# Entering the cross attention by another order of steps, with the keys and values of units 1 to 4 projected while the first context is on its way

**Profile.** The page is one execution under the profiler, slowest core; times in us unless marked ns, Lnnn a source line. Parts: engine busy times, 40 slices in busy tenths (PEclk is TensorE's granted clock), DMA queues, the critical chain, the costliest instruction groups (busy, mean ns, idle before and its releaser), DMA issues. The chain is left out here.

```text
span 1036.4 us, 20838 instructions
## 1 busy us (share of the span) xinstructions
PE 791.3 (76%) x6660; PEld 596.2 (58%) x6692; DVE 704.5 (68%) x1595; ACT 470.8 (45%) x898; POOL 416.1 (40%) x657
## 2 busy tenths in 40 slices
PE   4999999999999377999999999999610000009994
PEld 2676677677666255777777777777510000009884
DVE  4888888788878345878888878877348860007773
ACT  3755565565554144666566666565201100004441
POOL 5311221231120262544555544533122127756775
PEclk9999999999999778999999999999755555559998
DMA  5700000000000363100000100000020001123331
GB/s 134 144 22 11 10 20 10 10 10 20 0 1 2 82 104 70 42 22 22 21 20 22 38 20 20 10 1 2 1 97 0 0 16 55 53 63 90 102 102 41
DMA packets 49574, 39.17 MB, mean 38 GB/s; under 512 B 7778, under 2 KB 42980, under 8 KB 49264
## 3 DMA queue, kind: packets, MB, share of 16 engines
q1 hardware_dynamic: 44912, 29.83, 12.5%
q0 software_dynamic: 4320, 8.53, 2.5%
q10 hardware_dynamic: 288, 0.13, 0.0%
HBM read 20.69 MB, written 13.78 MB: 33 GB/s over the span
## 5 line engine op out<-in xcount | busy, mean ns | idle before, releaser
L790 DVE TENSOR_REDUCE self_mx<-self_sc 128x16 f32<-128x1024 f32 x64 | 78.4, 1224 | 30.6 <-PE self_sc L437 30.1
L347 POOL TENSOR_SCALAR kx<-self_kt,gmask,bkg 128x512 f32<-128x512 f32 x32 | 24.3, 768 | 172.4 <-ACT self_kt L644 172.4
L692 ACT ACTIVATE cross_pts<-cross_pt 128x512 f32<-128x512 f32 x128 | 69.1, 589 | 51.4 <-PE cross_pt L452 51.4
L1011 PE MATMUL bank<-consts,e_xn 128*128 128x128 f32 x71 | 20.4, 288 | 93.6 <-DVE e_xn L1178 93.5
L790 DVE TENSOR_REDUCE cross_mx<-cross_sc 128x16 f32<-128x1024 f32 x64 | 78.4, 1224 | 15.9 <-PE cross_sc L437 12.0
L692 ACT ACTIVATE self_pts<-self_pt 128x512 f32<-128x512 f32 x128 | 68.9, 590 | 42.8 <-PE self_pt L452 42.4
L1178 DVE TENSOR_SCALAR e_xn<-row 128x128 f32<-128x128 f32 x71 | 26.2, 369 | 87.6 <-DMA row<-sorted_rows 87.1
L797 DVE TENSOR_TENSOR self_sh<-self_sc,self_mx 128x1024 f32<-128x1024 f32 x64 | 78.4, 1225 | 6.9
L971 POOL DMA_INDIRECT out_dram<-orow,row x71 | 69.9, 985 | 32.0 <-DVE orow L1185 18.2
L797 DVE TENSOR_TENSOR cross_sh<-cross_sc,cross_mx 128x1024 f32<-128x1024 f32 x64 | 78.2, 1222 | 4.7
L966 POOL DMA_INDIRECT sorted_rows<-rows,slots x64 | 61.8, 965 | 47.4 <-DVE slots L1165 28.2
(11 more groups left out here) (208 smaller groups left out, 1951.8 us busy)
## 6 DMA issues: line engine op xcount, KB each, us to landing
sorted_rows<-pad SPq DMA_DIRECT2D x1, 4686.0 KB, 23.5
row<-sorted_rows SPq DMA_DIRECT2D x71, 66.0 KB, 1.9
self_xin<-x_tiles_dram SPq DMA_DIRECT2D x16, 256.0 KB, 2.9
cross_xin<-x_rows_dram SPq DMA_DIRECT2D x16, 256.0 KB, 2.9
cross_ct<-ctx_turned_dram SPq DMA_DIRECT2D x16, 256.0 KB, 2.7
ctxt<-ctx SPq DMA_DIRECT2D x62, 64.0 KB, 2.4
w<-w_dram SPq DMA_DIRECT2D x2, 1024.0 KB, 6.0
out_dram<-orow,row POOLq DMA_INDIRECT x71, 2.3
```

Of the source, the lines that this page charges most:

```text
L347: nc.gpsimd.tensor_scalar(m.kx[:, fu, :, g, :], kt[:, :].rearrange("p (b k) -> p b k", b=UB), m.gmask[:, g:g + 1], m.bkg[:, n_att, g:g + 1 ...
L692: nc.scalar.activation(pts[:, c % 2, jj, :, :], pt[:, jj, :, :], ACT.Exp).then_inc(exp_ready, 1)
L790: nc.vector.tensor_reduce(mx[:, c % 2, :], scores_of(c), AX.X, ALU.max).then_inc(max_ready, 1)
L1011: nc.tensor.transpose(px[n % 2], xn[:, n % 2, :], m.ident[:, :]).then_inc(xt_ready, 1)
```

**Timings so far.**

| what | value |
| --- | --- |
| time, median of 3 | 1038.46 us (1038.27 to 1039.24) |
| the profiled execution's own time | 1038.28 us |
| its span | 1036.4 us |
| TensorE matmul busy | 791.3 us (76%) |
| VectorE busy | 704.5 us (68%) |
| ScalarE busy | 470.8 us (45%) |
| GpSimd busy | 416.1 us (40%) |
| granted TensorE clock, mean | 0.882 |

**Task.**

```python
x = x + attn(layernorm(x))            # Q, K, V, time bias, softmax, context (transposed), Wo
x = x + xattn(layernorm(x), ctx_1024) # q from x; k, v from ctx_1024; mask; softmax; wo
x = x + ffn(layernorm(x))             # 8 experts, token picked by top-k of each expert, gelu
```

**Change tried.** The ctx of units 0 to 4 is loaded during the self attention into a new buffer `m.early`. The lead-in steps of the cross block are written out by hand: context pieces are issued before x; k and v of units 0 to 4 are projected before the first y is needed, k copied back over `m.early`, v with its bias into `m.vc`; the first x is normalized by VectorE, and half of the first q spread by it. In units 0 to 3 neither k nor v is projected; GpSimd and ScalarE spread k from `m.early`, and GpSimd copies v from `m.vc` into its layout instead of VectorE. The mask table takes the place of a table of the self attention.

```diff
+EARLY = 4
-            maskb = s.sb(pre + "maskb", [P, 2 * G * T], BF16)
+            maskb = m.tab[:, 0, :]
         def units(eng, unit):
-            if cross:
-                unit(-2, 0)
-            unit(-1, 1)
+            if not cross:
+                unit(-1, 1)
...
@@ sync, load(i, u)
+                    if known(i) and i <= EARLY:
+                        return
                     wait(sp, v_done, i - 1)
                     sp.dma_start(ct[:, u, :], ...)
...
+            if cross:
+                turn_context(sp, 0, (0, 1), head_moved[0])
             load(0, 0)
-            if cross:
-                turn_context(sp, 0, (0, 1), head_moved[0])
             load(1, 1)
...
+                for i in range(EARLY + 1):
+                    sp.dma_start(m.early[:, i, :], a["ctx_turned"][i]).then_inc(m.early_loaded, 16)
+            if cross:
+                load(4, 0)
+                load(5, 1)
+            with sp.Fori(3 if cross else 2, UNITS // 2) as k:
...
@@ gpsimd, spread_k(f, fu)
+                if expanded_early(f):
+                    wait_apart(pool, k_ready_by_pool, by_pool * (f + 1))
+                    wait_apart(pool, out_ready, UB // 2 * (f - 1))
+                    for b in range(2):
+                        r = slice(64 * b, 64 * b + 64)
+                        nc.gpsimd.tensor_copy(m.vb[r, fu, :, :, b, :, 0:HD], m.vc[r, f - 1, :]...).then_inc(v_expanded, 1)
...
@@ gpsimd, lead-in of the cross block
+                move_ctx(0)
+                bias_x(0, 0)
                 spread_k(0, 0)
+                pool.wait_ge(moments_ready, UT)
+                nc.gpsimd.tensor_scalar(veps[:, :], moments[:, :, 1], EPS, None, ALU.add).then_inc(rstd0_ready, 1)
+                pool.wait_ge(rstd0_ready, 1)
+                nc.gpsimd.tensor_tensor(rstd[:, :], veps[:, :], m.minus_half[:, :], ALU.pow).then_inc(rstd0_ready, 1)
+                move_ctx(1)
+                bias_x(1, 1)
+                bias_x1(0, 0)
+                normalize_x(1, 1)
+                bias_x1(1, 1)
...
@@ tensor
+            def project_early(f):
+                banks = [sc[(f - 1) % 2][:, jj, :, :, :].rearrange("p g b k -> p (g b k)") for jj in range(2)]
+                wait(pe, k_copied, f - 1 if f > 2 else 0)
+                wait(pe, v_kept, f - 2)
+                nc.tensor.matmul(banks[0], wk, keys_in(f, 0), start=True, stop=True).then_inc(k_done, 1)
+                for t in range(UT):
+                    last = nc.tensor.matmul(banks[1][:, P * t:P * t + P], keys_in(f, 0)[:, P * t:P * t + P], wv, start=True, stop=True)
+                last.then_inc(v_done, 1)
...
-                pe.wait_ge(c_loaded[0], 16)
+                pe.wait_ge(m.early_loaded, 16 * (EARLY + 1))
                 project_k(0, 0, 0)
                 project_v(0, 0)
+                project_early(1)
+                project_early(2)
+                pe.wait_ge(v_ready, 2)
+                project_y(0, job)
+                project_early(3)
+                project_early(4)
+                pe.wait_ge(k_copied, 1)
+                pe.wait_ge(xn_ready, UT)
+                turn_tiles(turned_bank(0), xn, xt_ready)
+                project_y(1, pv[:, :, :].rearrange("p g n -> p (g n)"))
+                pe.wait_ge(x1_ready, 1)
+                project_q(0)
...
-                if c == (2 if cross else 3) and live(f, UNITS) and not (cross and known(f) and f == 0):
+                if c == (2 if cross else 3) and live(f, UNITS) and not expanded_early(f):
                     project_v(f, fu)
...
@@ scalar, lead-in of the cross block
                 copy_k(0)
+                copy_early(1)
+                copy_early(2)
                 spread_k(0, 0, range(G))
+                copy_early(3)
+                copy_early(4)
+                copy_x(0)
+                spread_q(0, 0, (0, 1))
...
@@ vector, lead-in of the cross block
                 spread_v(0, 0)
+                keep_v(1)
+                keep_v(2)
+                add_y(0, job[:, :])
+                measure_first(0)
+                keep_v(3)
+                normalize_first()
+                keep_v(4)
+                add_y(1, pv[:, :, :].rearrange("p g n -> p (g n)"))
+                spread_first_q()
+                measure_first(1)
```

More of the change, by code:

```diff
@@ L196, in attention @@
             c_loaded = [sem(f"c_loaded{u}") for u in range(2)]
+            v_kept, v_expanded, q0_by_dve, rstd0_ready = (sem(n) for n in ("v_kept", "v_expanded", "q0_by_dve", "rstd0_ready"))
             y_copied, y_ready, x_biased, x1_ready, x1_biased = (sem(n) for n in ("y_copied", "y_ready", "x_biased", "x1_ready", "x1_biased"))
@@ L251, in turn_context, with keys_in, expanded_early, v_by_dve @@
                 eng.dma_start(m.ctxt[:, i, q, :], m.ctx[rows:rows + 16, i % (H // 2), :, :]).then_inc(moved, 16)
-        def keys_in(fu):
-            return ct[:, fu, :] if cross else xnt[:, :]
+        def keys_in(f, fu):
+            if not cross:
+                return xnt[:, :]
+            return m.early[:, f, :] if known(f) and f <= EARLY else ct[:, fu, :]
+        def expanded_early(f):
+            return cross and known(f) and 0 < f <= EARLY
+        def v_by_dve(f):
+            if not cross or (known(f) and f == 0):
+                return 2 * (f + 1)
+            return 2 * (f + 1 - EARLY)
+        def keys_of(f):
+            return m.early[:, f, :] if expanded_early(f) else kt[:, :]
         def units(eng, unit):
-            if cross:
-                unit(-2, 0)
-            unit(-1, 1)
+            if not cross:
+                unit(-1, 1)
             unit(0, 0)
@@ L321, in _ @@
                     .then_inc(m.filled, 16)
-            with sp.Fori(2, UNITS // 2) as k:
+                for i in range(EARLY + 1):
[4 more added lines that the diff above has]
+            with sp.Fori(3 if cross else 2, UNITS // 2) as k:
                 load(2 * k, 0)
@@ L327, in _, with normalize_rows @@
         def _(pool):
-            def normalize_rows(i, src, moments, negmean, veps, rstd, out, moments_ready, step, turned_before, ready):
+            def normalize_rows(i, src, moments, negmean, veps, rstd, out, moments_ready, step, done, turned_before, ready):
                 wait_apart(pool, moments_ready, UT * (i + 1))
@@ L334, in normalize_rows @@
                 nc.gpsimd.tensor_scalar(negmean[:, :], moments[:, :, 0], -1.0, None, ALU.mult).then_inc(step, 1)
-                wait_apart(pool, step, 3 * i + 2)
+                wait_apart(pool, step, 3 * done + 2)
                 nc.gpsimd.tensor_tensor(rstd[:, :], veps[:, :], m.minus_half[:, :], ALU.pow).then_inc(step, 1)
-                wait_apart(pool, step, 3 * i + 3)
+                wait_apart(pool, step, 3 * done + 3)
                 wait_apart(pool, turned_before, i)
@@ L345, in spread_k @@
                 wait_apart(pool, k_copied, f + 1)
+                if expanded_early(f):
+                    wait_apart(pool, scores_ready, UB // 2 * (f - 1))
                 for g in POOL_GROUPS:
-                    nc.gpsimd.tensor_scalar(m.kx[:, fu, :, g, :], kt[:, :].rearrange("p (b k) -> p b k", b=UB),
+                    nc.gpsimd.tensor_scalar(m.kx[:, fu, :, g, :], keys_of(f).rearrange("p (b k) -> p b k", b=UB),
                                             m.gmask[:, g:g + 1], m.bkg[:, n_att, g:g + 1], ALU.mult, ALU.add)\
                         .then_inc(k_ready_by_pool, 1)
+                if expanded_early(f):
+                    wait_apart(pool, k_ready_by_pool, by_pool * (f + 1))
+                    wait_apart(pool, out_ready, UB // 2 * (f - 1))
+                    for b in range(2):
+                        r = slice(64 * b, 64 * b + 64)
+                        nc.gpsimd.tensor_copy(m.vb[r, fu, :, :, b, :, 0:HD], m.vc[r, f - 1, :].rearrange("p (x h c d) -> p x h c d", h=H // 2, c=2, d=HD))\
+                            .then_inc(v_expanded, 1)
+                    wait_apart(pool, v_expanded, 2 * f)
             def move_ctx(i):
@@ L369, in normalize_x @@
             def normalize_x(i, u):
-                normalize_rows(i, xin[:, u, :, :], moments, negmean, veps, rstd, xn, moments_ready, rstd_step, xt_ready, xn_ready)
+                normalize_rows(i, xin[:, u, :, :], moments, negmean, veps, rstd, xn, moments_ready, rstd_step, i - 1 if cross else i,
+                               xt_ready, xn_ready)
             def self_unit(su, u):
@@ L392, in cross_unit @@
                     wait_apart(pool, x2_kept, z + 1)
-                    normalize_rows(z, x2, moments2, negmean2, veps2, rstd2, x2, moments2_ready, rstd2_step, xn2_turned, xn2_ready)
-                if live(f, UNITS) and not (known(f) and f == 0):
+                    normalize_rows(z, x2, moments2, negmean2, veps2, rstd2, x2, moments2_ready, rstd2_step, z,
+                                   xn2_turned, xn2_ready)
+                if live(f, UNITS):
                     spread_k(f, fu)
@@ L398, in cross_unit, with bias_x, bias_x1 @@
```

(108 more changed lines are left out.)

**Outcome.** New time over old: 0.9924, so faster.

The changed kernel took 1030.66 us (median of 4, 1029.26 to 1031.84) against 1038.85 us for the kernel before, timed beside it (1038.27 to 1041.06): a ratio of 0.9924, 95% interval 0.9908 to 0.9939, or 7.9 us less by that ratio (8.2 between the medians).

The account below looks back on a forecast made before the run. The prediction took the load of x of unit 3, queued behind 48 context transfers, as the bound, with TensorE the limit behind it. It summed 4.2 + 6.0 = 10.2 us to 1028.3 us, range 1024.5 to 1032.0.

Parts of the forecast that it names:

- an earlier entry: Lead-in of the cross block: the row copy of unit 0 ends 4.2 us earlier, moving x of unit 3 as much.
- projections taken out of units 1 to 3: Units 1 to 3 on TensorE: 2.0 of 2.28 us of key and value projections saved in each, 6.0 us.
- The forecast's rival: Cross block: first x late, row copy ends 5 us later, GpSimd copies cancel the projections' saving; 1043.5 us, slower 0.02.
- Whatever the lead-in gains beyond the start of those 48 transfers is waited away: SyncE's queue: x of unit 3 stays behind 48 context transfers (32.03 us), so further lead-in gains become waiting there.

**Why the prediction was right in its mechanism, and where its terms were off.**

The forecast was 10.2 us faster, in two terms: 4.2 us for an earlier entry and 6.0 us for projections taken out of units 1 to 3. The kernel became 7.9 us faster by the timed runs and 8.0 us by the span of the two profiles. Below, pair 4u + c is pair c of unit u, its time is the start of VectorE's maximum, and the gate is the load of x of unit 3, which SyncE's queue issues only behind 48 context transfers.

**The main cause.** The new order of the entry lets the 48 context transfers go out 4.7 us sooner, and x of unit 3 behind them 4.8 us sooner, counted from the start of the cross block, and three units have less work on TensorE. Of the 8.0 us, 4.98 are gained between the first DMA issue of the cross block and pair 5, and 3.87 between pairs 5 and 15, where three units have neither k nor v to project; 1.47 us are lost ahead of the cross block, and 0.62 gained behind pair 15, where the traces of kernels with the same work differ by up to 1.9 us. The halves were taken apart on the chip: with the new order of the entry alone, and the projections of units 1 to 4 back in the units, the kernel took 1033.18 us against 1037.85 us of the kernel before, timed beside it (ratio 0.9963, interval 0.9950 to 0.9975), about half of the whole change's 0.9924. That 8.0 came out inside the range is in part luck: 2.1 us too many for the projections and a loss of 1.5 us that was not in the sum stand against 0.8 us too few for the entry and the 0.62.

**The entry, right in size.** The row copy of unit 0 is the GpSimd step that frees SyncE to load x of unit 2 and then to issue the 48 context transfers. It ended at 364.79 us before, and the forecast put it 4.2 us earlier (its own terms add up to 360.5, not 360.6). It ended at 361.77 in a run whose cross block began 1.47 us later, so 4.5 us earlier counted from the entry, and x of unit 3 was issued 4.8 us earlier. The forecast's rival was a first x that lands late and GpSimd copies that hold the units up. GpSimd's added copies took 1.32 us for two, and units 1 to 3 became shorter all the same.

**"Whatever the lead-in gains beyond the start of those 48 transfers is waited away": right as an order of the queue, but next to nothing was there to wait away.** VectorE's wait for x of unit 3 was 7.95 us before and 7.77 after, because the work ahead of it also moved by 4.8 us. The gate costs the same in both kernels. With x of unit 3 issued behind 16 of the 48 transfers, the kernel before took 1029.65 us and the changed one 1020.77: each becomes 7 to 8 us faster (ratios to the kernel before of 0.9932, and of 0.9845 against 0.9924), and with the gate open the change is still worth 8.9 us. The lead-in did bring the first score nearer the entry by 6.0 us (29.71 to 23.73 us), but the second pair gave 4.1 back: TensorE stood 4.05 us for the context copy of unit 2 (the line below), which GpSimd did behind the normalization of unit 1's x, and VectorE had measured that x only after spreading q. Unit 0, without its projections, regained 2.9 us. That this came out at the gate's own 5 us is a coincidence that the forecast did not see.

```profile
375.06 2.05 PE L599 MATMUL cross_job<-wo,cross_yctx 128*128 128x128 f32 x8 [4.05 <-POOL cross_yctx L397]
```

**The projections, mis-sized: 6.0 us forecast, 3.9 measured.** The term that was off counts 2.0 of the 2.28 us of k and v as saved in each unit because TensorE was 99% busy. In the two kernels with x of unit 3 moved up no slow clock disturbs unit 1: pair 5 to pair 15 took 54.23 us without the change and 50.75 with it, so 3.5 us are the projections' and the other 0.4 came with the clock between pairs 5 and 6. With the gate open, the pair that lost its key projection of 1.12 us became 0.9 us shorter in each of the three units. The pair that lost its value projection of 1.16 us became 0.5 us shorter in unit 1 and 0.1 in units 2 and 3. There ScalarE stood next in line: three spreads of q (2.1 us), a spread of k (0.8), and only then the exponentials (1.1) that TensorE's next transposes need. With the spread of k put behind the exponentials, those pairs shortened by 0.6, 0.3 and 0.3 us, and TensorE then waited for GpSimd's normalization of x2 (x after the cross attention). A busy share of 99% tells who binds now, not by how much the next engine is behind; here that was 0.1 us in units 2 and 3.

**The loss of 1.47 us ahead of the cross block was not in the sum, and its cause stays open.** Most of it arises at the start of the self attention: VectorE's first maximum came at 21.63 us before and at 22.65 after, the second at 25.65 and 26.98, 1.33 us later. The 8 score matmuls ahead of the first took 1.21 and 1.92 us. Before, the granted clock was 0.50 from 18 to 20 us, 0.64 from 20 to 21 and 1.00 from there. After, the clock column reads 1.00 from 17 to 25 us and does not fit the durations: these 8 matmuls took 1.93 us where the granted clock was 0.50 (373.58 us, before) and 1.03 where it was 1.00 (24.57 us, before). By their durations, then, TensorE ran at its lower level for longer in the run after.

```profile
17.20 1.99 PE L517 MATMUL self_job<-wqkv,self_xnt 128*128 128x128 f32 x8 [2.88 <-ACT qx L629]
...
20.37 1.21 PE L437 MATMUL self_sc<-kx,qx 64*128 64x256 f32 x8
...
21.63 1.23 DVE L790 TENSOR_REDUCE self_mx<-self_sc 128x16 f32<-128x1024 f32 x1 [1.00 <-PE self_sc L437]
```

```profile
17.42 2.08 PE L582 MATMUL self_job<-wqkv,self_xnt 128*128 128x128 f32 x8 [2.88 <-ACT qx L727]
...
19.81 15.73 SPq L342 DMA_DIRECT2D early<-ctx_turned_dram  x1
...
20.68 1.92 PE L497 MATMUL self_sc<-kx,qx 64*128 64x256 f32 x8
...
22.65 1.23 DVE L899 TENSOR_REDUCE self_mx<-self_sc 128x16 f32<-128x1024 f32 x1 [1.70 <-PE self_sc L497]
```

The first fence is the timeline before, the second the one after. The three traces that load ctx of five units ahead all show the late rise (first maximum at 22.65, 22.44 and 22.83 us); the three that load one or none do not (21.63, 21.63, 21.66). But the first of these loads is issued only at 19.8 us, when VectorE and TensorE are already late by 0.3 us in the run shown, and the 8 matmuls of the value projection, which begin ahead of it at 17.2 to 17.6 us, already took 2.08 us in each of the three late traces and 1.77 to 1.99 in the others. So the difference does not begin with these loads. The loss is also not of one size: the three kernels enter the cross block 1.47, 0.98 and 1.34 us later than the kernel before. Six traces, with one each, do not tell chance from cause.

**What to carry to other kernels.**

Before counting what a shorter lead-in brings, look in the DMA queue for a load that program order puts behind a long run of others: here one load of x, moved up 32 places, was worth 7 to 8 us in either kernel, about as much as a rewrite of the entry with four units' projections taken out. When work leaves the engine that is 99% busy, follow each pair or tile by itself and find the second-latest wait in it, because the saving ends there. Count the stretches from a common event inside the kernel, such as the entry of a block, so that a shift ahead of it isn't booked on the change.

**What the runs showed of the hardware.**

- The granted clock's rise after a stop is not a fixed cost. TensorE came out of the wait for x of unit 3 at 399.50 us in the changed kernel and at 399.37 in the same kernel with ScalarE's spread of k put behind its exponentials; read microsecond by microsecond, the granted clock was at 0.50 until about 405.5 in the first (0.75 on the mean of 405 to 406) and until about 408.8 in the second (0.62 on the mean of 408 to 409). After the same wait for x of unit 3, and the same work, the 16 value matmuls of the next pair took 1.52 us in the first and 1.93 us in the second, and the 8 score matmuls behind them 1.03 and 1.54; pair 5 to pair 6 took 5.33 and 6.89 us. In the windows below (behind the length and the busy time of five engines stands the granted clock; 0.50 is its lower level, 1.2 GHz) the first line is of the changed kernel, the second of the other. The Trainium skill, "TensorE: Matmul & The Clock Gate", Part 1, says that the chip's look at TensorE's activity runs freely and does not begin with the kernel, so that the moment of the rise varies; these two traces agree that it varies, by some 3 us here, and no run shows why.

```profile
404.00:408.00 4.00, 3.93 (x34) 2.70 (x33) 2.09 (x5) 2.88 (x5) 4.00 (x6) 0.81 0.14 18
```

```profile
404.00:408.00 4.00, 4.00 (x27) 2.74 (x27) 1.38 (x3) 2.48 (x5) 3.94 (x7) 0.50 0.12 43
```

- Context transfers of 64 KB left SyncE's queue every 0.66 to 0.68 us: 48 took 31.87 to 32.40 us in the four traces where they go out in one run, and the 32 behind an x moved up took 21.15 and 21.55 us.
- Four normalizations of 128x128 took VectorE 3.24 us in the new lead-in (0.81 each), and GpSimd 1.74 us in the old one; in the expert stage a VectorE operation of that form has a mean of 369 ns. In the new lead-in GpSimd was running two additions of 1.26 us in that time. Whether they disturbed each other was not tried.

```profile
358.87 3.24 DVE L965 TENSOR_SCALAR cross_xn<-cross_xin,cross_moments,cross_rstd 128x128 f32<-128x128 f32 x4 [0.97 <-POOL cross_rstd L452]
...
359.29 1.26 POOL L439 TENSOR_TENSOR cross_xin<-cross_xin,bo_row 128x512 f32<-128x512 f32 x1
```
